# The middle stage of a three-stage transformer kernel, with its two last norms merged and its elementwise work divided anew

## The edit

The block ahead of the Gelu stage goes. Its loads are issued behind the load of the first batch, the weights are split inside the stage (ScalarE makes `fi_hi`, VectorE `fo_hi` and `fi_lo`, GpSimd `fo_lo`), and the first transposes wait for their batch alone. The rows `fo_g` and `fo_be` are multiplied by tanh(g_xattn) once; GpSimd adds `fo_be` to `x`, so that the layer's norm, gain, shift and gated sum become two passes of VectorE where there were four. The layer norm of y and the RMS norm share one set of moments and one root: rsqrt(v + 1e-5) and rsqrt of v(1 + 1e-6) + 1e-11 come out of one `pow` over 8 columns, and `h` is not written any more. The stored output is y(1 + c) - c mean(y), made by ScalarE. The RMS weight is applied to the transposed rows, where it is one number for each partition, in the Gelu stage and in the expert stage. Six of the eight Gelu slices have their low part made on VectorE, where there were four. `x2_tok` has three buffers, `slot_now` and the scatter semaphore two each, and some steps stand elsewhere in the period.

```diff
-POOL_LO, DVE_LO = (2, 3, 4, 5), (0, 1, 6, 7)
+POOL_LO, DVE_LO = (3, 4), (0, 1, 2, 5, 6, 7)
...
+            load_x2(0)
+            sp.dma_start(gate_raw[:, :, :], A["gate_w"]).then_inc(rows_in, 16)
...
+            def base(b):
+                pool.wait_ge(x_in[b % 2], loads(b, 2))
+                pool.tensor_tensor(x_tok[:, b % 2], x_tok[:, b % 2], row("fo_be"), ALU.add) \
+                    .then_inc(base_made, 1)
...
+            def y_root_of(b):
+                pool.wait_ge(y_var_made, 2 * (b + 1))
+                pool.tensor_tensor(y_rstd[:, :, :].rearrange("p n q -> p (n q)"),
+                                   y_var[:, :, :].rearrange("p n q -> p (n q)"), neg_half[:, :],
+                                   ALU.pow).then_inc(y_root, 1)
...
+            pool.wait_ge(fo_hi_made, 1)
+            pool.tensor_tensor(fo_lo[:, :, :], fo_raw[:, :, :], fo_hi[:, :, :].bitcast(F32),
+                               ALU.subtract).then_inc(fo_lo_made, 1)
...
+            for n in ("fo_g", "fo_be"):
+                pool.tensor_scalar(rows[n][:, :], rows[n][:, :], tanh_g[:, 0:1], 0.0, ALU.mult,
+                                   ALU.add).then_inc(scaled, 1)
...
+                    if gelu and s == 1:
+                        residual(i)
+                    if first and s == 2:
+                        base(i - 1)
+                    if first and s == 3:
+                        s_root_of(i - 1)
...
+                    if first and s == 6:
+                        y_root_of(i - 1)
+                    if second and s == 7:
+                        scatter(i - 2)
...
+            def output(b):
+                act.wait_ge(coef_step, 3 * (b + 1))
+                act.wait_ge(hn_made, (b + 1) * QT)
+                for qt in range(QT):
+                    act.activation(x_tok[:, b % 2, qt], x_tok[:, b % 2, qt], ACT.Identity,
+                                   bias=coef[:, 1, qt:qt + 1], scale=coef[:, 2, qt:qt + 1]) \
+                        .then_inc(out_made, 1)
...
+            def low_hn(b, mt):
+                dve.wait_ge(hn_hi_made, b * KD + mt + 1)
+                dve.scalar_tensor_tensor(hn_lo[:, mt], ps[:, BANK[f"hn{mt}"]],
+                                         rms_col[:, mt:mt + 1], hn_hi[:, mt].bitcast(F32),
+                                         ALU.mult, ALU.subtract).then_inc(hn_lo_made, 1)
...
+                for qt in range(QT):
+                    dve.scalar_tensor_tensor(s_tok[:, qt], s_tok[:, qt], mv[:, 0, qt, 0:1],
+                                             rows["fo_g"][:, :], ALU.subtract, ALU.mult) \
+                        .then_inc(gained, 1)
...
+                    dve.scalar_tensor_tensor(x_tok[:, b % 2, qt], s_tok[:, qt], s_rstd[:, qt:qt + 1],
+                                             x_tok[:, b % 2, qt], ALU.mult, ALU.add) \
+                        .then_inc(y_made, 1)
...
+                for qt in range(QT):
+                    dve.tensor_scalar(hn_tok[:, k, qt, 0:D], x_tok[:, k, qt], mv[:, 1, qt, 0:1],
+                                      y_rstd[:, 1, qt:qt + 1], ALU.subtract, ALU.mult) \
+                        .then_inc(hn_made, 1)
...
+            def period(i, gelu, first, second, following):
                 for s in range(KF):
...
+                    if s == 2:
+                        if second:
+                            for mt in range(KD):
+                                low_hn(i - 2, mt)
+                        if first:
+                            layer_sum(i - 1)
+                    if s == 3 and first:
+                        layer_moments(i - 1)
+                    if s == 4:
+                        if second:
+                            begun[0] = route_to_picks(i - 2)
+                        if first:
+                            gated_sum(i - 1)
+                        if following:
+                            low_in(i + 1, 0)
+                    if s == 5 and first:
+                        sum_moments(i - 1)
+                    if s == 6:
+                        if second:
+                            route_to_slots(i - 2, begun[0])
+                        if following:
+                            low_in(i + 1, 1)
+                        if first:
+                            hidden(i - 1)
                     if gelu and s in DVE_LO:
                         low_slice(i, s)
...
-                dve.tensor_tensor(x_lo[:, k, mt], ps[:, 7, 0:GR], x_hi[:, k, mt].bitcast(F32),
-                                  ALU.subtract).then_inc(xlo_made, 1)
+                dve.scalar_tensor_tensor(x_lo[:, k, mt], ps[:, 7, 0:GR], rms_col[:, mt:mt + 1],
+                                         x_hi[:, k, mt].bitcast(F32), ALU.mult, ALU.subtract) \
+                    .then_inc(xlo_made, 1)
```

More of the change, by code:

```diff
@@ L933, in gelu_phase @@
     fi_b = sb("fi_b", [P, KF])
-    neg_half = sb("neg_half2", [P, QT])
+    neg_half = sb("neg_half2", [P, 2 * QT])
     before = sb("before", [P, P], BF16)
     ones_sq = sb("ones_sq", [P, P], BF16)
+    gate_raw = sb("gate_raw", [P, KD, NE])
+    g_raw = sb("g_raw", [P, 2])
     fi_col = lambda mt: fi_b[:, mt:mt + 1]
     fi_raw, fo_raw = A["fi_raw"], A["fo_raw"]
[L939 to L993, removed]
@@ L1023, in gelu_phase, with in_bank @@
     picks = sb("picks", [P, QT, NE], BF16)
-    slot_now = sb("slot_now", [P, 2 * QT], U32)
+    slot_now = sb("slot_now", [P, 2, 2 * QT], U32)
     ps = ctx.enter_context(nc.psum_tensor("ps_g", [P, 8, S], F32))
-    FI, FO, MISC = 0, 2, 6
-    BANK = {"hn0": 6, "hn1": 7, "lg": 6, "in0": 7, "rank": 6, "in1": 7}
-    x2_in, x_in = [sem("x2_in0"), sem("x2_in1")], [sem("gx_in0"), sem("gx_in1")]
+    FI, FO = 0, 2
+    BANK = {"hn0": 6, "hn1": 7, "lg": 6, "rank": 6}
+    def in_bank(b, mt):
+        return 6 if b == 0 and mt else 7
@@ L1033, in gelu_phase @@
+    rows_in, fi_hi_made, fi_lo_made, fo_hi_made, fo_lo_made = (
+        sem(n) for n in ("rows_in", "fi_hi_made", "fi_lo_made", "fo_hi_made", "fo_lo_made"))
+    gate_hi_made, gate_lo_made, zeroed, ones_made, iota_made, tanh_made, scaled = (
+        sem(n) for n in ("gate_hi_made", "gate_lo_made", "zeroed", "ones_made", "iota_made",
+                         "tanh_made", "scaled"))
+    x2_in = [sem(f"x2_in{k}") for k in range(3)]
+    x_in = [sem("gx_in0"), sem("gx_in1")]
     tr_in, a_hi_made, a_lo_made = sem("g_tr_in"), sem("a_hi_made"), sem("a_lo_made")
-    res_made = sem("g_res_made")
@@ L1040, in gelu_phase @@
[L1040 to L1045, removed]
+    s_stats, s_aggr, s_var_made, s_root, gained, y_made = (
+        sem(n) for n in ("s_stats", "s_aggr", "s_var_made", "s_root", "gained", "y_made"))
@@ L1046, in gelu_phase @@
+    y_stats, y_aggr, y_var_made, y_root, hn_made, coef_step, out_made = (
+        sem(n) for n in ("y_stats", "y_aggr", "y_var_made", "y_root", "hn_made", "coef_step",
+                         "out_made"))
     stored = sem("g_stored")
@@ L1049, in gelu_phase, with loads, scatters @@
                                               ("lg_mm", "picks_made", "rank_mm", "slots_made"))
[L1050 to L1056, removed]
-    def run(eng, period):
[L1062 to L1069, removed]
+    route, row_made = sem("route"), sem("row_made")
+    scattered = [sem("scattered0"), sem("scattered1")]
+    n_rows = 5 + len(GELU_ROWS)
+    def loads(b, ring):
+        return 16 * (b // ring + 1)
+    def scatters(b):
+        return 16 * 2 * QT * (b // 2 + 1)
+    def run(eng, period):
+        for i in range(B + 2):
+            period(i, i < B, 1 <= i <= B, i >= 2, i < B - 1)
     with nc.Block() as block:
@@ L1074, in _ @@
         def _(sp):
[L1075 to L1093, removed]
@@ L1095, in _, with load_x2, load_x, store @@
-            run(sp, period)
+            def load_x2(b):
+                if b >= 3:
+                    sp.wait_ge(sum_made, (b - 2) * QT)
+                sp.dma_start(x2_tok[:, b % 3], scratch["x2"][b]).then_inc(x2_in[b % 3], 16)
+            def load_x(b):
+                if b >= 2:
+                    sp.wait_ge(stored, 16 * (b - 1))
+                sp.dma_start(x_tok[:, b % 2], A["x"][b]).then_inc(x_in[b % 2], 16)
+            def store(b):
+                sp.wait_ge(out_made, (b + 1) * QT)
+                sp.dma_start(scratch["out"][b * S:(b + 1) * S, :].rearrange("(p q) d -> p q d", q=QT),
+                             x_tok[:, b % 2]).then_inc(stored, 16)
@@ new lines, in _ @@
+            load_x2(0)
+            sp.dma_start(gate_raw[:, :, :], A["gate_w"]).then_inc(rows_in, 16)
+            sp.dma_start(fi_b[:, :], A["fi_b"]).then_inc(rows_in, 16)
+            sp.dma_start(rms_col[:, :], A["rms_cols"]).then_inc(rows_in, 16)
+            for n in GELU_ROWS:
+                sp.dma_start(rows[n][:, :], A[n].partition_broadcast(P)).then_inc(rows_in, 16)
+            sp.dma_start(g_raw[:, 0:1], A["g_xattn"].partition_broadcast(P)).then_inc(rows_in, 16)
+            sp.dma_start(g_raw[:, 1:2], A["g_ffn"].partition_broadcast(P)).then_inc(rows_in, 16)
@@ L1096, in _ @@
```

(187 more changed lines are left out.)

225 lines of the change are left out of this document (110 added, 115 removed).

## The computation

```
s  = gelu(a @ fi_w + fi_b) @ fo_w + fo_b + a           # a: the attention output (x2)
L  = (s - mean(s)) * rsqrt(var(s) + 1e-5) * fo_g + fo_be
y  = x + tanh(g_xattn) * L
h  = (y - mean(y)) * rsqrt(var(y) + 1e-5)              # layer norm without weights
hn = rms_weight * h * rsqrt(mean(h*h) + 1e-6)          # input of gate and experts
pick = top2(softmax(hn @ gate_w.T))
out  = y + tanh(g_ffn) * (h + experts(hn, pick))       # here only y + tanh(g_ffn) * h is stored
```

## Where the time went without the edit

| | before |
|---|---|
| median of 3 runs | 2243.79 us |
| profiled execution, its own time | 2244.22 us |
| span of its trace | 2242.5 us |
| mean granted clock of TensorE | 0.912 |
| busy: TensorE, VectorE, ScalarE, GpSimd | 84%, 68%, 53%, 54% |
| last instruction of attention ends / first row load of the Gelu stage | 1165.0 / 1167.7 us |
| first matmul of the first product | 1191.3 us |
| first instruction of the expert stage | 1534.2 us |

### Its profile

The page is one execution under the profiler, slowest core; times in us unless marked ns, Lnnn a source line. Parts: engine busy times, 40 slices in busy tenths (PEclk is TensorE's granted clock), DMA queues, the critical chain, the costliest instruction groups (busy, mean ns, idle before and its releaser), DMA issues. The chain is left out here.

```text
span 2242.5 us, 36497 instructions
## 1 busy us (share of the span) xinstructions
PE 1886.7 (84%) x12326; PEld 1358.7 (61%) x12326; DVE 1515.0 (68%) x3086; ACT 1195.5 (53%) x2271; POOL 1217.5 (54%) x1009
## 2 busy tenths in 40 slices
PE   1897999999999999979947878741999999999996
PEld 0544445555555455535426767640988998998996
DVE  5486678787777777857714888872666666666663
ACT  0165566666666666646624323311666666666663
POOL 6443454645445654432342355541677777777775
PEclk8598899999999999989868889965999999999998
DMA  2555445455565344555011121214666666666662
GB/s 82 126 102 108 107 93 116 91 117 116 111 129 119 90 105 100 100 108 100 16 66 47 44 80 50 83 57 145 201 201 203 185 199 200 190 196 201 193 185 65
DMA packets 117006, 270.75 MB, mean 121 GB/s; under 512 B 15674, under 2 KB 49722, under 8 KB 116436
## 3 DMA queue, kind: packets, MB, share of 16 engines
q1 hardware_dynamic: 102516, 249.70, 41.2%
q0 software_dynamic: 14304, 18.72, 4.6%
HBM read 196.63 MB, written 71.73 MB: 120 GB/s over the span
## 5 line engine op out<-in xcount | busy, mean ns | idle before, releaser
L701 DVE TENSOR_REDUCE nraw<-ps 128x1 f32<-128x512 f32 x1024 | 648.8, 680 | 253.5 <-PE ps L848 252.1
L614 ACT ACTIVATE spare<-ps 128x512 f32<-128x512 f32 x1024 | 571.0, 602 | 386.4 <-PE ps L858 384.6
L1728 POOL TENSOR_TENSOR u_lo<-u_f,u_hi 128x256 fp32r<-128x256 f32 x273 | 342.2, 1263 | 167.0 <-ACT u_hi L1758 167.0
L1829 PE MATMUL ps_e<-x_hi,we_hi 128*128 128x256 f32 x1092 | 316.7, 290 | 4.5 <-DVE we_lo L1650 4.4
L848 PE MATMUL ps<-kst,qst 50*128 50x512 f32 x1024 | 289.3, 458 | 22.3 <-DVE nraw L701 17.0
L1829 PE MATMUL ps_e<-x_hi,we_lo 128*128 128x256 f32 x1092 | 305.6, 280 | 0.0
L1829 PE MATMUL ps_e<-x_lo,we_hi 128*128 128x256 f32 x1092 | 305.5, 280 | 0.0
L870 PE MATMUL ps<-spare,vaug 128*32 128x512 f32 x2048 | 286.6, 633 | 0.0
L858 PEld LDWEIGHTS ps<-qst,kst 52*128 52x128 f32 x1024 | 105.9, 189 | 297.8 <-ACT spare L614 205.3
L858 PE MATMUL ps<-qst,kst 52*128 52x512 f32 x1024 | 280.0, 513 | 7.3 <-ACT spare L614 7.0
L1689 DVE TENSOR_TENSOR u_f<-ps_e,silu 128x256 f32<-128x256 f32 x273 | 115.3, 422 | 237.2 <-PE ps_e L1829 139.0
(11 more groups left out here) (222 smaller groups left out, 3884.0 us busy)
## 6 DMA issues: line engine op xcount, KB each, us to landing
we_raw<-in_experts_w SPq DMA_DIRECT2D x117, 896.0 KB, 4.7
parts_kept<-parts SPq DMA_DIRECT2D x64, 512.0 KB, 3.2
kst<-parts_kept SPq DMA_DIRECT2D x192, 128.0 KB, 4.7
qst<-parts_kept SPq DMA_DIRECT2D x192, 128.0 KB, 6.7
x_raw<-xs SPq DMA_DIRECT2D x39, 259.0 KB, 2.8
x<-sum_tok SPq DMA_DIRECT2D x16, 512.0 KB, 2.6
x_tok<-x SPq DMA_DIRECT2D x16, 512.0 KB, 3.6
x_tok<-in_x SPq DMA_DIRECT2D x8, 512.0 KB, 4.4
```

What stands on the lines that cost most here:

```text
L614: act.activation(probs[:, e % 8], ps[:, score_bank(e, par)], ACT.Exp, scale=SCALE).then_inc(exp_made, 1)
L701: dve.tensor_reduce(nraw[:, g % 2, qt, half, i:i + 1], ps[:, max_bank(m, par)], AX.X, ALU.max, negate=True).then_inc(max_made, 1)
L1728: pool.tensor_tensor(u_lo[:, it], u_f[:, slot], u_hi[:, it].bitcast(F32), ALU.subtract).then_inc(ulo_made, 1)
L1829: ins = pe.matmul(ps[:, 2 * slot + c, 0:GR], left, right, start=m == 0, stop=m == len(terms) - 1)
```

## On the chip

New time over old: 0.9668, so faster.

The changed kernel takes 2169.86 us (median of 4 runs, 2168.13 to 2174.44), the kernel before, timed beside it, 2244.18 us: a ratio of 0.9668 (95% interval 0.9644 to 0.9691), or 74 us less. The profiled execution took 2174.44 us by its own time, with a span of 2172.7 us; it is the longest of the four.

A forecast was written before the change was run, and what follows sets the result against it. The prediction took VectorE to bound the Gelu stage, with TensorE the limit after the change; savings of 42 + 4 + 14 + 9 = 69 us gave 2175 us, and it predicted 2173 us, 8 times in 10 between 2146 and 2202.

The forecast's parts named there:

- VectorE sets the pace, TensorE will be the limit: Gelu stage: VectorE, busy 33.9 of 40 us, sets the pace; at about 26 us a period it leaves TensorE the limit.
- About 9.5 us of VectorE's work leave a period: Gelu stage: norm of s, shift, third moments and output pass leave VectorE, about 9.5 us of busy time a period.
- the output pass: Gelu stage: VectorE's pass making the stored output leaves it, rows near 0.47 us apiece, 1.9 us a pass.
- The norm of s with its wait: Gelu stage: VectorE loses the norm pass of s, 4.0 us, and its wait for the root, 3.5 us a period.
- A period of 38 us before and 31 after: Gelu stage's batches: 7 us saved in each of six full periods, 42 us, and 4 us in the first two.
- Start of the stage: Start of the Gelu stage: first transposes no longer wait for weights to be split; load issued first saves about 14 us.
- Tail: End of the Gelu stage, last batch's transposes: one root and four passes fewer save about 9 us.
- Experts off the path: Expert stage: the changed operations lie off the path, so no time was counted for them.
- The way in which it could have become slower: Gelu stage: VectorE's fixed order makes TensorE wait each step, clock drops to half, about 2255 us; slower 0.03.

## Review

### Why the prediction was right, and which of its terms were off

The main cause of the 74 us: in each batch of the Gelu stage VectorE's chain of work and waits was longer than TensorE's work, and the change shortened it until TensorE set the pace. Per batch, from the first product's first matmul to the second product's last over eight batches, the stage went from 35.7 us (285.2 / 8) to 28.5 (228.4 / 8), which is 57 of the 74 us. In these batches TensorE stood idle for 49.3 us before and 7.6 us after. Two parts of the change, each put alone into the old kernel, show it: the layer norm split so that its first pass needs no root took 28.6 us off the run (2244.22 to 2215.58), and the shift and the third set of moments left out took 23.9 us off (2246.33 to 2222.46). Their batches took 32.7 and 32.5 us, that is 23.5 and 25.4 of the 56.9 us; the two were not tried together. And the four passes that the change had taken off VectorE, put back into the changed kernel with their results unused, cost 46.8 us.

With these four passes back the batches took 271.4 us against 285.2 in the old kernel, so 13.8 of the 56.9 us come from the rest of the change: the order of the steps, the third buffer, one root fewer, the low slices divided anew. No run tries these apart. The traces show where some of it may lie: with the four passes back the norm of s waits 1.2 us for its root, which no longer stands behind the scatters, where it waited 3.5, and the pair of operations named `weighed`, which took 3.6 us beside operations of GpSimd, takes 0.4 us with nothing beside it. Against that, one low slice takes 2.9 us beside GpSimd where it took 0.7.

Point by point:

- *VectorE sets the pace, TensorE will be the limit.* Right: VectorE was busy for 33 of 38 us in the old kernel's steady batches and is busy for 23 to 25 of 28 to 32 now, while TensorE hardly waits. But VectorE's amount of work alone did not set the pace, as the prediction had it. Before, the root of s waited in GpSimd's queue behind eight scatters: VectorE stood for 3.5 us in each period, and the output pass, which lies beside the scatters, was free.
- *About 9.5 us of VectorE's work leave a period, the output pass with 1.9 of them.* The output pass is the step that failed. With it left out the old kernel took 2249.71 us against 2246.33 (ratio 1.0008, 0.9992 to 1.0024), and its period went from 38.4 to 38.0 us. The passes were also sized by the mean length of one instruction; these overlap, and the trace's busy time of 11.6 us for 28 of them gives 1.7 us a pass, not 1.9, and 3.7 for the norm, not 4.0.
- *The norm of s with its wait, 4.0 and 3.5 us a period.* The largest part, and rightly on the list. Splitting the norm alone gave less a period than the sum of the two, 38.4 to 34.8 us, as a slice of GpSimd stretched the next pass instead and VectorE waited 2.0 us for TensorE.
- *A period of 38 us before and 31 after, 42 us in six full periods and 4 in the first two.* The 38 us do not follow from the sum given for them: 186 matmuls at 40 us for 205 are 36.3 us, which would have made the six periods worth 32 us. The trace has 38.4, so this slip did no harm, by luck. The 31 us were too many: the steady period is 29.8 us, as in-order waits for logits and transposes cost next to nothing. Cut at the first matmul of the third batch, the first two batches gained 1.5 us (48.0 to 46.5) and the six behind them 55.3.
- *Start of the stage, 14 us.* The trace has 16.7 us; with the block ahead of the stage put back the kernel takes 13.4 us more than the changed one, since ScalarE, waiting for the gate numbers and then loading its table, gives some back.
- *Tail, from the last batch's matmuls to the experts, 9 us.* 7.5 us in the traces.
- *Experts off the path.* Not quite. The stage took 707.0 to 708.3 us in the four traces with the old expert code and 710.3 to 712.6 in the four with the new, about 4 us more. The high parts of its inputs got slower, 381 to 472 ns, and the low parts, 414 to 474 ns; that these are the cause was not tried.

The terms made 69 us. One credited a pass that was free and one put a cost of about 4 us at nothing, others were too small, and the errors went against each other: that 2173 us came so near 2169.86 is in part luck. The way in which it could have become slower, TensorE waiting in each step at half clock, did not come: in the batches the mean granted clock rose from 0.91 to 0.96. How much of a batch's gain is the higher clock was not tried apart; by the traces TensorE's idle time fell by 41.8 us and its busy time, for the same matmuls, by 15.1 (235.9 to 220.8).

### What to carry to other kernels

Follow one period of the limiting engine through the timeline until the same instruction comes again, and ask of each pass whether it lies on that ring; a pass beside another engine's longer work can be worth nothing (here 1.7 us a period left out, and no change), one behind a late result its length and more (here one pass fewer and no wait behind it, 28.6 us). A small result that another engine makes, like a root, should not stand in that engine's queue behind a burst of transfers; rewrite the algebra so that the next pass doesn't need it. Keep loads that are wanted late off the in-order queue ahead of the first useful work; here that, with the block's other work, was worth 13 us.

### What was not expected of the hardware

GpSimd stretches some of VectorE's operations and not others. In the timeline of the changed kernel:

```profile
1357.81 2.42 POOL L1065 TENSOR_TENSOR x_tok<-x_tok,row_fo_b 128x1024 f32<-128x1024 f32 x1
...
1358.88 1.42 DVE L1227 TENSOR_TENSOR s_tok<-ps_g,x_tok 128x256 f32<-128x256 f32 x4
1360.20 2.36 POOL L1070 TENSOR_TENSOR gx_tok<-gx_tok,row_fo_be 128x1024 f32<-128x1024 f32 x1
1360.22 2.90 DVE L1218 TENSOR_TENSOR gelu_lo<-gelu_out,gelu_hi 128x512 fp32r<-128x512 f32 x1
```

The sums, which read one operand from PSUM, keep their 1.42 us for four beside GpSimd's addition. The low slice, with two operands in SBUF, takes 2.90 us instead of 0.68 and ends 0.6 us after GpSimd's second addition. So the stretch moves with the order of the steps: the operation `weighed`, 1.61 us apiece in the old kernel's batches, takes 0.19 in the new one, and the low slices, 0.68 before, take 1.0. The Trainium skill, "GPSIMD Engine Reference", section "1. Specifications", says that GpSimd's SBUF interfaces are shared with VectorE, with contention for VectorE instructions that have two SBUF inputs or run in a 2-port performance mode; the trace agrees with that rule, by its 2.90 and 1.42 us.

A root on GpSimd of 8 columns costs more than one of 4: in the changed kernel 1.2 us for 128x4 and 1.6 to 2.0 us for 128x8. Before, the roots of y and h took 1.0 and 1.4 us, so merging them spared GpSimd only 0.4 us of work; VectorE's wait of 0.9 us for the root of h, seen in each period of the old kernel, is gone with it. The merged root was not tried alone.
